# A routed feed-forward layer with the router's outputs on the partitions, and its coefficients summed in four column groups of TensorE

### What is the reference?

```python
def _layernorm(x): (x - mean) / sqrt(var + 1e-5)          # over the last axis

def _L1_ffn_ref(hidden_states, router_w, router_b, expert_w, expert_b):
    TOP_K = 2
    E, O, _ = expert_w.shape                                   # 8 experts, 256 outputs
    h = hidden_states.reshape(T, H)                            # H = 256
    logits = (h @ router_w.T + router_b).reshape(T, O, E)      # a router for every output
    probs = softmax(logits, axis=-1)
    w, sel = top_k(probs, TOP_K)
    w = w / sum(w, axis=-1)
    c = zeros((T, E)).at[t_idx, sel].add(w)                    # summed over the 256 outputs
    expert_out = einsum('th,eoh->teo', h, expert_w) + expert_b
    return einsum('te,teo->to', c, expert_out)

x = x + L0_xattn(ln(x), ctx); x = x + L0_ffn(ln(x))
x = x + L1_xattn(ln(x), ctx); x = x + _L1_ffn_ref(ln(x))      # the change acts here
x = x + L2_xattn(ln(x), ctx); x = x + L2_ffn(ln(x))
x = x + L3_xattn(ln(x), ctx); x = x + L3_ffn(ln(x))
```

### What does the change do?

The logits are computed with the 256 outputs of an expert on the partitions (two blocks `ob` of 128) and all 256 tokens in the columns, so that the weights are the stationary operand. ScalarE adds the bias, now one value per partition, as it takes the logits out of PSUM. VectorE finds the two largest as before, and forms `odds` = 2*logit - (m1 + m2) and a mask logit >= m2; ScalarE takes the sigmoid of odds, and VectorE multiplies it by the mask. The sum over the outputs is done by TensorE: 16 products with a 128 x 32 `pick` matrix, expert e in column group e % 4, all into one bank. The result is copied, and a small product with `fold` gives it by token. GpSimd has nothing left in this layer but the normalisation's power. All products of tile 1 are made before those of tile 0 and copied to SBUF by ScalarE, and the values' turns stand between tile 0's products. Tile 0's products are added by VectorE from PSUM in two sums (`part` and x_res). For tile 1, six of eight products are added by TensorE through diagonal matrices of c, and two by VectorE. The added lines and their context (the lines taken out are those of the function listed above):

```diff
+            GROUPS = 4
+            GROUP = P // GROUPS
+            BY_PE = 6
...
+            lg = take([KB, E, TOK])
+            hi1, lo1 = take([4, TOK]), take([4, TOK])
+            odds = take([E, TOK])
+            products_1 = take([E, O])
...
+            CB, BIAS, TURNED_C, OB = 4, 5, 6, 7
...
+            ORDER = (0, 1, 4, 5, 2, 3, 6, 7)
+            def logit(ob, e):
+                return ps[:, ob * PAIRS + e // 2, e % 2 * TOK:(e % 2 + 1) * TOK]
...
+                def two_largest(ob):
+                    for i in range(2):
+                        eng.wait_ge(lb, ob * E + (i + 1) * HALF)
+                        a, b = (lg[:, ob, e:e + 2, :] for e in (2 * i, HALF + 2 * i))
+                        nc.vector.tensor_tensor(hi1[:, 2 * i:2 * i + 2, :], a, b, ALU.max)
+                        vs.mark(nc.vector.tensor_tensor(lo1[:, 2 * i:2 * i + 2, :], a, b, ALU.min))
                     vs.wait()
                     h, w = (x.rearrange("p (a b) o -> p a b o", b=2) for x in (hi1, lo1))
                     nc.vector.tensor_tensor(hi2, h[:, :, 0, :], h[:, :, 1, :], ALU.max)
@@ -986,131 +989,153 @@
                     vs.mark(nc.vector.tensor_tensor(lo2, w[:, :, 0, :], w[:, :, 1, :], ALU.max))
                     vs.wait()
                     vs.mark(nc.vector.tensor_tensor(lo2, mid2, lo2, ALU.max))
+                    nc.vector.tensor_tensor(m1, hi2[:, 0, :], hi2[:, 1, :], ALU.max)
                     nc.vector.tensor_tensor(lo3, hi2[:, 0, :], hi2[:, 1, :], ALU.min)
                     vs.wait()
+                    vs.mark(nc.vector.tensor_tensor(m2, lo2[:, 0, :], lo2[:, 1, :], ALU.max))
+                    vs.wait()
+                    vs.mark(nc.vector.tensor_tensor(m2, m2, lo3, ALU.max))
+                    vs.wait()
+                    vs.mark(nc.vector.tensor_tensor(both, m1, m2, ALU.add))
+                    vs.wait()
+                def wide(x):
+                    return x.unsqueeze(1).broadcast_to([P, HALF, TOK])
+                def weights(ob):
+                    halves = [slice(n * HALF, (n + 1) * HALF) for n in range(2)]
+                    for n in halves:
+                        nc.vector.scalar_tensor_tensor(odds[:, n, :], lg[:, ob, n, :], 2.0, wide(both), op0=ALU.mult, op1=ALU.subtract).then_inc(om_, 1)
+                    eng.wait_ge(om_, 2 * ob + 2)
+                    for n in halves:
+                        vs.mark(nc.vector.tensor_tensor(lg[:, ob, n, :], lg[:, ob, n, :], wide(m2), ALU.is_ge))
+                    vs.wait()
+                    for i, n in enumerate(halves):
+                        eng.wait_ge(sm_, 2 * ob + i + 1)
+                        nc.vector.tensor_tensor(lg[:, ob, n, :], lg[:, ob, n, :], odds[:, n, :], ALU.mult).then_inc(wm, 1)
+                values_vector(vs)
+                eng.wait_ge(*b_in)
+                two_largest(0)
+                weights(0)
+                eng.wait_ge(wm, 2)
+                two_largest(1)
+                weights(1)
+                eng.wait_ge(ct, 1)
+                nc.vector.tensor_copy(c, ps[:, TURNED_C, 0:T * E].rearrange("p (t e) -> p t e", t=T)).then_inc(cs, 1)
+                eng.wait_ge(cs, 1)
+                eng.wait_ge(em, 2 * PAIRS)
+                eng.wait_ge(ec, PAIRS)
+                def product(e):
+                    return ps[:, e // 2, e % 2 * O:(e % 2 + 1) * O]
+                vs.mark(nc.vector.tensor_scalar(part, product(0), c[:, 0, 0:1], None, ALU.mult))
+                eng.wait_ge(ct, 2)
+                vs.mark(nc.vector.tensor_tensor(x_res[:, 0, :], x_res[:, 0, :], ps[:, BIAS, 0:O], ALU.add))
+                vs.wait()
+                for e in range(1, E):
+                    to = part if e % 2 == 0 else x_res[:, 0, :]
+                    vs.mark(nc.vector.scalar_tensor_tensor(to, product(e), c[:, 0, e:e + 1], to, op0=ALU.mult, op1=ALU.add))
+                    if e % 2 == 0 or e == E - 1:
                         vs.wait()
+                vs.mark(nc.vector.tensor_tensor(x_res[:, 0, :], x_res[:, 0, :], part, ALU.add))
+                vs.wait()
+                for e in range(BY_PE, E):
+                    vs.mark(nc.vector.scalar_tensor_tensor(x_res[:, 1, :], products_1[:, e, :], c[:, 1, e:e + 1], x_res[:, 1, :],
+                                                           op0=ALU.mult, op1=ALU.add))
+                    vs.wait()
+                eng.wait_ge(rm, 1)
+                nc.vector.tensor_tensor(x_res[:, 1, :], x_res[:, 1, :], ps[:, OB, 0:O], ALU.add).then_inc(x_done, 1)
             def gpsimd(gs):
                 ln_gpsimd(gs, 3)
             def scalar(ss):
                 eng = ss.eng
                 ln_scalar(eng, 3)
+                eng.wait_ge(*b_in)
+                for ob in range(KB):
+                    for n, e in enumerate(ORDER):
+                        if n % 2 == 0:
+                            eng.wait_ge(lm, ob * PAIRS + n // 2 + 1)
+                        nc.scalar.activation(lg[:, ob, e, :], logit(ob, e), ACT.Identity, bias=router_b[:, ob, e:e + 1]).then_inc(lb, 1)
+                def sigmoids(ob):
+                    for n in range(2):
+                        eng.wait_ge(om_, 2 * ob + n + 1)
+                        half = odds[:, n * HALF:(n + 1) * HALF, :].rearrange("p e t -> p (e t)")
+                        nc.scalar.activation(half, half, ACT.Sigmoid).then_inc(sm_, 1)
+                def products_copied(n):
+                    eng.wait_ge(em, n + 1)
+                    nc.scalar.activation(products_1[:, 2 * n:2 * n + 2, :].rearrange("p e o -> p (e o)"), ps[:, n, :], ACT.Copy).then_inc(ec, 1)
+                sigmoids(0)
+                for n in range(PAIRS):
+                    products_copied(n)
+                for n in range(CTILES // VFILL):
+                    values_turned_scalar(ss, n)
+                sigmoids(1)
+                eng.wait_ge(cm, 1)
+                nc.scalar.activation(cT, ps[:, CB, 0:TOK], ACT.Copy).then_inc(cc, 1)
+                eng.wait_ge(cs, 1)
+                for e in range(BY_PE):
+                    nc.scalar.activation(diagonal[:, e, :], ident[:], ACT.Copy, scale=c[:, 1, e:e + 1]).then_inc(dg, 1)
             def tensor(ts):
                 eng = ts.eng
                 eng.wait_ge(vc, KB * VCH)
                 ln_tensor(eng, 3)
                 eng.wait_ge(*w_in)
                 xnT_ready(eng, 3)
+                for ob in range(KB):
+                    for n, e in enumerate(ORDER):
+                        for kb in range(KB):
+                            m = nc.tensor.matmul(logit(ob, e), router[:, kb, e * O + ob * P:e * O + (ob + 1) * P], xnT[:, kb, :],
+                                                 start=kb == 0, stop=kb == KB - 1)
+                        if n % 2:
+                            m.then_inc(lm, 1)
+                def products(t, n):
+                    if t:
+                        eng.wait_ge(lb, E)
+                    else:
+                        eng.wait_ge(ec, n + 1)
                     for kb in range(KB):
+                        m = nc.tensor.matmul(ps[:, n, :], xnT[:, kb, t * P:(t + 1) * P], expert[:, kb, n * BANK:(n + 1) * BANK],
                                              start=kb == 0, stop=kb == KB - 1)
                     m.then_inc(em, 1)
+                for n in range(PAIRS):
+                    products(1, n)
+                eng.wait_ge(lb, KB * E)
+                values_turn(0)
+                for n in range(PAIRS):
+                    if n + 1 < CTILES // VFILL:
+                        values_turn(n + 1)
+                    products(0, n)
+                for ob in range(KB):
+                    for e in range(E):
+                        if e % HALF == 0:
+                            eng.wait_ge(wm, 2 * ob + e // HALF + 1)
+                        g = e % GROUPS
+                        m = nc.tensor.matmul(ps[g * GROUP:(g + 1) * GROUP, CB, 0:TOK], pick[:, e, :], lg[:, ob, e, :], start=ob == 0 and e < GROUPS,
+                                             stop=ob == KB - 1 and e >= E - GROUPS, skip_group_check=True)
+                m.then_inc(cm, 1)
+                eng.wait_ge(cc, 1)
+                eng.wait_ge(vt_cp, CTILES // VFILL)
                 for t in range(T):
+                    m = nc.tensor.matmul(ps[:, TURNED_C, t * E:(t + 1) * E], cT[:, t * P:(t + 1) * P], fold, start=True, stop=True)
+                m.then_inc(ct, 1)
                 for t in range(T):
+                    m = nc.tensor.matmul(ps[:, (BIAS, OB)[t], 0:O], cT[:, t * P:(t + 1) * P], expert_b, start=True, stop=t == 0)
+                    if t == 0:
+                        m.then_inc(ct, 1)
+                for e in range(BY_PE):
+                    eng.wait_ge(dg, e + 1)
+                    m = nc.tensor.matmul(ps[:, OB, 0:O], diagonal[:, e, :], products_1[:, e, :], start=False, stop=e == BY_PE - 1)
+                m.then_inc(rm, 1)
...
+        "m1_router_b": blocks(f["L1_ffn_router_b"].reshape(D, 8)),
```

(92 more changed lines are left out.)

### What does the profiler show before the change?

How to read it: one execution, slowest core, us unless ns; L and a number is a source line. 1 busy time by engine, 2 the same in 40 slices (tenths; PEclk the granted TensorE clock), 3 DMA queues, 4 the chain that set the end, 5 groups by cost and what they waited for, 6 DMA issues and landing times.

```text
span 587.5 us, 9942 instructions; the slowest of 8 cores (576.0 to 587.5 us)
## 1 busy us (share of the span) xinstructions
PE 476.9 (81%) x3722; PEld 344.0 (59%) x3753; DVE 392.3 (67%) x813; ACT 295.4 (50%) x606; POOL 243.6 (41%) x272
## 2 busy tenths in 40 slices
PE   2997899988589283688888876688989989957996
PEld 2553778855434132366666664366648779946985
DVE  4566586765779983699999993859523254226776
ACT  3564454544300311799999996366653354214441
POOL 2203256322203500366677661878763300033782
PEclk9999799997778566588899996899999966997899
DMA  8991000049100008920000000000090050000000
GB/s 191 278 312 27 1 1 2 1 131 308 67 1 0 0 0 248 326 82 2 2 2 2 3 2 1 0 0 1 1 303 2 2 161 0 1 0 1 1 2 18
DMA packets 7527, 36.47 MB, mean 62 GB/s; under 512 B 2261, under 2 KB 3333, under 8 KB 5560
## 3 DMA queue, kind: packets, MB, share of 16 engines
q1 hardware_dynamic: 7480, 35.84, 20.1%
HBM read 35.58 MB, written 0.26 MB: 61 GB/s over the span
## 4 chain that ended last, share of the span: by engine, by line
PE 50%; DVE 24%; issue 11%; ACT 7%; POOL 5%; DMA 2%; SPq 1%; DVEq 0%; POOLq 0%
PE ps L376 11%; DVE arena_a L1455 4%; PE ps L2161 3%; ACT arena_a L1507 3%; PE ps L1306 3%; PE ps L2168 2%; PE ps L2123 2%; PE ps L1229 2%; PE ps L1556 2%; PE ps L660 2%; DMA ctxT<-in_ctxT 2%; PE ps L1098 2%; ACT arena_c L1420 2%; DVE xn L168 2%; PE ps L1547 1%
## 5 line engine op out<-in xcount | busy, mean ns | idle before, releaser
L1455 DVE TENSOR_SCALAR_CACHE_REDUCE arena_a<-ps,arena_c 128x1024 bf16<-128x1024 f32 x64 | 83.9, 1310 | 6.6 <-PE ps L1547 3.4
L1507 ACT ACTIVATE arena_a<-ps,arena_c 128x1024 f32<-128x1024 f32 x64 | 76.4, 1194 | 3.9 <-DVE arena_a L1455 3.9
L456 POOL TENSOR_TENSOR arena_c_r<-arena_a,arena_c_r 128x512 fp32r<-128x512 f32 x33 | 44.0, 1334 | 65.8 <-ACT arena_c_r L446 65.2
L376 PE MATMUL ps<-arena_c_r 128*128 128x256 f32 (+1 forms) x378 | 69.6, 327 | 0.9 <-DVE arena_c_r L564 0.9
L376 PEld LDWEIGHTS ps<-arena_c_r 128*128 128x128 f32 x378 | 54.8, 205 | 6.0 <-DVE arena_c_r L564 1.1
L1556 PE MATMUL ps<-ident_hf,arena_a 128*128 128x128 f16 x512 | 41.9, 229 | 16.7 <-ACT arena_c L1420 9.9
L1556 PEld LDWEIGHTS ps<-ident_hf,arena_a 128*128 128x128 f16 x512 | 31.9, 102 | 35.6 <-POOL arena_a L1406 28.1
L149 POOL TENSOR_SCALAR var_e<-bn_mv 128x2 f32<-128x2 f32 x8 | 1.5, 191 | 106.9 <-DVE bn_mv L161 106.9
L1547 PE MATMUL ps<-arena_c 128*128 128x512 bf16 x98 | 35.9, 431 | 4.5 <-ACT arena_c L1496 1.5
L1406 POOL TENSOR_SCALAR arena_a<-arena_a,arena_c 128x1024 f32<-128x1024 f32 x32 | 35.8, 1119 | 3.1
L1406 POOL TENSOR_SCALAR arena_a<-arena_a 128x1024 f32<-128x1024 f32 x32 | 33.5, 1046 | 2.5
(11 more groups left out here) (324 smaller groups left out, 1152.5 us busy)
## 6 DMA issues: line engine op xcount, KB each, us to landing
arena_a<-in_m_wa SPq DMA_DIRECT2D x1, 2176.0 KB, 9.7
arena_a<-in_m_wb SPq DMA_DIRECT2D x1, 2176.0 KB, 15.9
arena_b<-in_m_w SPq DMA_DIRECT2D x1, 2176.0 KB, 9.7
ctxT<-in_ctxT SPq DMA_DIRECT2D x2, 1024.0 KB, 12.4
arena_a<-in_m_wa SPq DMA_DIRECT2D x1, 2048.0 KB, 15.4
arena_a<-in_m_wb SPq DMA_DIRECT2D x1, 2048.0 KB, 21.1
arena_a<-in_m_w SPq DMA_DIRECT2D x1, 2048.0 KB, 28.1
arena_a<-in_ctx SPq DMA_DIRECT2D x1, 2048.0 KB, 10.7
```

Source lines behind the costliest of these rows:

```text
L376: m = nc.tensor.matmul(to, a, b, start=start and n == 0, stop=stop and n == 2, **kw)
L456: nc.gpsimd.tensor_tensor(w_l[:, b % DEEP], wab[:, :, :, b * P:(b + 1) * P], w_h[:, b % DEEP], ALU.subtract).then_inc(rests, 1)
L1455: nc.vector.tensor_scalar(scaled, score(i, half), nsq[:, j, h:h + 1], start, ALU.mult, ALU.min, accum_out=bias[:, i % 2, half:half + 1]).t ...
L1507: nc.scalar.activation(part(n, half, ex), score(n, half), ACT.Exp, scale=sq[:, j, h:h + 1], bias=bias[:, n % 2, half:half + 1], accum_out= ...
```

### How fast was the old version?

| what | before |
|---|---|
| median of 3 runs | 585.54 us |
| the profiled execution's own time | 589.26 us |
| its span on the slowest core (core 2) | 587.5 us |
| spans of the 8 cores | 576.0 to 587.5 us |
| PE busy | 476.9 us (81%) |
| DVE busy | 392.3 us (67%) |
| ACT busy | 295.4 us (50%) |
| POOL busy | 243.6 us (41%) |
| window 176 to 211 us: PE, DVE, ACT, POOL busy | 23.12, 34.55, 8.54, 13.52 us |
| granted PE clock in 160 to 176, 176 to 211, 211 to 244 us | 0.75, 0.69, 0.61 |

### What happened to the run time?

The kernel now needs 1.7% less time.

The changed kernel took 574.86 us (median, 573.87 to 575.57 in 4 runs) against 585.34 us (584.58 to 585.62): ratio 0.9834, 95% interval 0.9815 to 0.9853, so it is 10.5 us faster. On the two chips of the experiments many executions, also of the kernel before (medians 588.86 and 597.58 us), had a lower granted clock on some cores, so the experiments are judged by the length of the layer on each of the eight cores of their profiled execution, and their times stand beside it.

What follows compares the result with a forecast made beforehand. VectorE was taken to stay the bound: removed loops and stalls against added passes put the layer's last addition near 211.5 us instead of 220.83, 9.3 us less. Forecast 576.5 us, range 573 to 581.

Steps and rivals of the forecast that it cites:

- the additions from there on: End of the layer, the chain of sums into x_res: some twelve operations at 0.5 us, from 205.4 to near 211.5 us.
- the accumulating loops: VectorE's loops with their two GpSimd calls, from 193.85 to 209.60 us: removed, 15.7 us of VectorE.
- new passes: Added on VectorE: per block, six passes over 1024 elements at an estimated 1.2 us each, so 7.2 us.
- The hold-up: VectorE operations over 256 elements take 2.56 and 2.57 us while GpSimd subtracts; both tiles' stretches lose such stalls.
- the sums on TensorE: TensorE's 16 sums over the outputs are cheap: 0.14 us each, from 16 four-group records in 2.31 us.
- TensorE's list: TensorE's logits, 16.8 us of products and turns in the layer end near 202 us and just fit.
- The feared case: TensorE at half speed through the denser stretch: products and sums end some 20 us later, about 592 us; slower: chance 0.03.

### Why was the prediction right, and what it had wrong?

**The main cause of the outcome.** The kernel is 10.5 us faster (585.34 to 574.86), and the layer 10.35 us shorter on the median of eight cores, because GpSimd no longer subtracts beside VectorE in this layer, and because all experts' products are ready when the coefficients come. The first part is 7.3 us: with GpSimd's subtraction alone left out of the kernel before, the layer fell from 56.96 to 49.70 us on the median core, and its part up to the coefficients (46.18 before) became 38.70 us, exactly that of the changed kernel. Put back into the changed kernel, GpSimd passes of that size made the layer 9.4 us longer (55.98 against 46.61). The second part is the 3.1 us at the end of the layer (10.92 to 7.81 us): with three pairs of products made late again the changed kernel's layer took 6.3 us more, and with the additions of tile 1 all on VectorE 4.1 us more. These are lengths of the layer. The kernels' times followed them only in part: with the subtraction left out the lowest time fell by 4.4 us, and in several of these kernels a stretch near 430 to 520 us took 92.6 to 95.8 us on some cores, at a lower granted clock, instead of 88.2. The kernel before had this on two of eight cores, the changed one on none; on the six others the whole span fell by 10.0 us, so it is not the main cause.

- **The time.** The prediction put the changed layer at 47.0 us from the first router product to the last addition, 9.3 us less, and the kernel at 576.5 us. The slowest core's layer took 47.1 us, the kernel 574.86 us. That the layer came out so near is in part luck: up to the coefficients by token the slowest core was 0.6 us faster than summed (40.3 against 40.9), and the additions from there on, put at 6.1 us as twelve operations at 0.5 us, took 6.8 us, with 0.69 us of waiting for TensorE in them. The gain was forecast as 9.0 us and measured as 10.5. Of the 1.5 us between, 0.3 us are the forecast's own, since 585.54 less 9.3 is 576.2 and not 576.5. The sum was also read from the core whose layer was the shortest of eight (56.7 against a median of 57.0), and in the changed kernel four of the eight cores had an end of 7.5 us where the slowest had 8.6. Whether these set the measured time is not shown. On a core with the longer end the four bias records took 2.05 us and a VectorE addition waited 0.36 us for them; on one with the shorter they took 1.11 us.
- **Its account of VectorE.** It subtracted "15.7 us" for the accumulating loops and added 14.4 us of new passes. As lengths both are right (the passes took 2.36 us per pair). As an account it hides the cause: 4.2 of the 15.7 us were one hold-up by GpSimd. Without it the loops are 11.5 us, less than the passes that replace them. The hold-up was named, but neither its size nor its share of the gain was given: two pairs of operations took 3.87 and 4.98 us beside GpSimd where such pairs take 0.75 and 0.69, which makes 7.4 us. The step that failed is the order of the reasons: the new layout and the sums on TensorE were treated as the saving, yet the part up to the coefficients takes 38.70 us with them and 38.70 us in the kernel before with only the subtraction left out. Their worth is that they need no such subtraction: with it done on VectorE in the kernel before, which then computes the whole layer, that part took 43.03 us, 4.3 more.
- **The hold-up as a mechanism.** In the trace of before, an operation over 256 elements with two operands in SBUF takes 2.56 us while GpSimd's 1024-wide subtraction runs, and 0.41 us after it. A VectorE operation with one operand in PSUM beside the same subtraction took 1.28 us for two, its usual time. GpSimd's memset held up nothing: beside it the accumulating operations took their 0.41 us in the kernel before, and a pair of 1024-wide passes its 2.36 us in the kernel with GpSimd passes put back. The Trainium skill, SBUF — State Buffer, section "SBUF: two separate sides", says it as "The shared pair is an **exclusive lock**, not a bandwidth split", taken by a VectorE operation with two SBUF inputs against a GpSimd operation that reads SBUF. By that rule the trace agrees, in all three of these observations: the held operation, the unharmed one with PSUM, and the harmless memset.
- **The sums on TensorE.** Predicted cheap from four-group products (16 records of 512 columns in 2.31 us), and they are: 16 records of 256 columns in 1.07 us at the full clock, 3.64 us when all stand in one group. The Trainium skill, TensorE: Matmul & The Clock Gate, section "Measured speedup vs the span model", gives 2.38 times for three column tiles; for four the runs here have 3.64 / 1.07 = 3.4 times. But the groups are worth only 1.4 us of the layer, because half of the sums run behind VectorE's passes in either form.
- **TensorE's list.** Predicted to end near 202 us and "just fit"; it ended near 199 us, since the granted clock in the stretch from 182 to 200 us was 0.92 (0.73 before). The feared case, half speed through the denser stretch, did not come: TensorE, busy for all 18.00 us of it, was mostly at 2.4 GHz. Its price was summed wrongly: a list that ends 20 us after 202 us is 19 us behind VectorE's 202.9, which makes about 595 us and not 592.

### What carries over to other kernels?

Where VectorE bounds a stretch, compare each of its operations with a twin of the same shape elsewhere in the trace: a row of 2.56 us beside twins of 0.42 is a wait inside the operation, which no list of idle times shows, and the busy share counts it as work. Moving an elementwise pass with two SBUF operands to GpSimd to relieve VectorE can cost more than doing it on VectorE: here 4.7 us of work there replaced 7.5 us of hold-up in the layer, though that kernel's lowest time fell by only 0.5 us. And put every product that doesn't need the late value ahead of it, since behind that wait it stands at the end, here often at the lower granted clock. When a change is judged by the kernel's time, compare the stretches behind it too, core by core: one of them can change by more than the change is worth.

### What did the runs show of the hardware that was not expected?

- A form of the sums that keeps TensorE busier went with a clock that stayed up. With the sums in one column group the granted clock was 1.00 from 200 to 212 us on the slowest core, and the four bias records took 1.10 us; with the sums in four groups it was 0.72 and they took 2.05 us. But four of the eight cores with four groups took 1.11 us as well, so the form of the sums does not decide it alone. TensorE had waited for VectorE 0.83 and 0.50 us between the quick sums. The shorter end paid back 0.37 us of 1.85.
- The hold-up is mutual. Two GpSimd subtractions that took 5.01 us beside 256-wide VectorE operations took 6.57 us beside 1024-wide ones (their operands differ too, the residual read four times over, so the length of the neighbours is not shown to be the cause).
- Twelve product records of 512 columns after the coefficients took 5.42 us at a granted clock of 0.94 and 8.34 us at 0.65, in two kernels with the same list there; the end of the layer followed, 8.4 against 11.2 us.
- A stretch some 210 us behind the changed layer, with the same instructions in all these kernels, took about 88, 93 or 96 us, on different cores of one execution. On a core of the kernel before with 95.7 us the granted clock was 0.56 for 20 us, on one with 88.1 us 1.00. With the subtraction on VectorE six of eight cores had the longer form, with it left out none.
